# A gate's loop over groups: top-two search and marks of one group placed ahead of ranks and one-hot rows of the group before it

## The chip, the cores and the metric

The kernel runs on one core of a Trainium2 chip. The metric is device time in microseconds of one execution, the median of several.

## What is computed

Four blocks follow each other on x, 16 x 128 tokens of width 128 (float32), each added to x and each taking a layer norm of x: a one-head cross-attention with a context of width 96, a mixture of experts with 8 experts, a cross-attention with 16 heads, and a second mixture of experts. The change lies in the gate of the last block:

```python
def _ffn(x, wi, bi, wo, bo):
    return jax.nn.selu(x @ wi + bi) @ wo + bo
gate_logits = _ffn(xf, gate_wi, gate_bi, gate_wo, gate_bo)   # 2048 tokens x 128, hidden 512
topv, topi = jax.lax.top_k(gate_logits, 2)
topv = topv / jnp.sum(topv, axis=-1, keepdims=True)
onehot = (topi[..., None] == jnp.arange(E)).astype(x.dtype)  # E = 8 experts
w = jnp.einsum('nk,nke->ne', topv, onehot)
h = jax.nn.selu(jnp.einsum('nh,ehf->enf', xf, exp_wi) + exp_bi[:, None, :])
out_e = jnp.einsum('enf,efh->enh', h, exp_wo) + exp_bo[:, None, :]
out = jnp.einsum('enh,ne->nh', out_e, w)
```

A gate logit is one of 128 numbers of a token, and only the two largest count; where one of the two has an index over 7, it chooses no expert. So few tokens choose an expert at all, and the kernel gathers those that do into 256 slots, 32 for each expert.

## The kernel before

Each engine has a program of its own, and all order between engines is by semaphores written by hand; on one engine the instructions run in the order in which the code issues them. The 16 tiles of 128 tokens form four groups of four (G = 4, GT = 4). The first three blocks fill the time to about 380 us. Then comes the gate, with these steps for a group g:

- Hidden layer. TensorE multiplies each of four chunks (`gate_hidden` of its program, line 590: one call into `mm`, line 457, two records of 128x512 in the trace). ScalarE takes exp and relu of each chunk (lines 1094 and 1095), and the vector engine combines them (`gate_selu`, line 1409). The hidden values of even and odd groups lie in two sets of buffers, `hid` and a part of `pb`.
- Logits. TensorE runs 16 products, each two records of 128x128 (lines 829 to 840), into bank ps7 (for the last two tiles of the last group into ps0), and counts `D_l` up after every second tile. Ahead of them it waits for the four selus of this group (`D_selu`) and for `D_glog` to reach g: the vector engine must have read the logits of group g-1 out of the bank.
- Top two. `gate_top` (line 1412) reads the bank and adds the bias (line 1416, into `glog`, which the trace names `w`; this counts `D_glog`), and `find_top` takes the eight largest and their indices of each tile (lines 1173 and 1176).
- Marks. `mark` (line 1423) casts the indices, compares them with 0 to 7 and adds the two results to `here` (lines 1426 to 1431, counting `E_here`). GpSimd sums `here` over the tiles of a group (`count_earlier`, lines 427 to 433, counting `E_earlier`).
- Ranks. TensorE counts with small products how many earlier tokens chose each expert (`rank_rows`, line 781, counting `E_rank`), for which it waits for `E_here` of that group and `E_earlier` of the one before. `place_rows` (line 1442) turns the count into ranks (lines 1448 and 1450) and, in `make_pick`, into one-hot rows `pick`, 128x1024 (line 1439, counting `E_pick`; the trace names this tile `qk`).
- Gather. TensorE multiplies the kept tokens by `pick` (`gather`, line 806: twelve records of 128x256). It waits for `E_pick`.

TensorE's order in this stage: hidden 0; then hidden 1, logits 0; then hidden 2, logits 1; then three transposes of the last tiles (line 823), which ScalarE copies back (line 1106), hidden 3, ranks 0, logits 2, gather 0; then ranks 1, logits 3, gather 1; and after the loop ranks 2, gather 2, two rounds of transposes of `pick` (line 852), ranks 3, the total, a transpose, gather 3, a transpose. The loop over experts follows, whose number of rounds is read from memory; here it is one. ScalarE copies the transposed rows (line 1117). SyncE stores x at the end.

The vector engine's order is in the loop below, where the change is. `link` (line 229) makes the engine wait for its own last instruction.

Of the kernel before, what the change touches and what calls it, by code (L numbers as in the profile page):

```python
# [43 lines left out]
def stretch(ap, axis, n):  # L44

    return ap.broadcast_to([n if k == axis else m for k, m in enumerate(ap.shape)])


def build(nc, x, ctxT, Wq0, bq0, Wk0, bk0, Wv0, bv0, Wg, W1, W2, Wq1, Wk1, Wv1, Wo1, bo1,
          gwi, gbi, gwo, gbo, ewi, ebi, ewo, ebo, out):  # L50
    with ExitStack() as stack:
# [5 lines left out]
        def sem(name):  # L57
            if name not in sems:
                sems[name] = stack.enter_context(nc.semaphore(name))
            return sems[name]  # L60

        def wait(eng, name, n):

            if not isinstance(n, int) or n > 0:
                eng.wait_ge(sem(name), n)
# [134 lines left out]
        def gate_chunk(n):  # L200


            g, f = n // F1, (0, 2, 3, 1)[n % F1]
            return g, f, ps[f]

        def logits_bank(g, t):

            return ps[0 if g == G - 1 and t >= GT // 2 else 7]
# [10 lines left out]
        def chunk_buffer(buffers, n):  # L219

            return buffers[n % 2][:, F0 * (n // 2 % 2):F0 * (n // 2 % 2 + 1), :]

        class Chain:
# [5 lines left out]
            def link(self, instruction, carried=False):  # L229

                self.n += 1
                instruction.then_inc(self.sem, 1)
                self.eng.wait_ge(self.sem, self.base + self.n)
                if carried and not isinstance(self.base, int):
                    carry_wait(self.eng)
# [906 lines left out]
        def _(dve):  # L1142
# [27 lines left out]
            def find_top(values, v=top, i=topi, n=GT):  # L1170

                for t in range(n):
                    last = dve.max(v[:, t, :], values(t))
                link(last, carried=True)
                for t in range(n):
                    last = dve.max_index(i[:, t, :], v[:, t, :], values(t))
                link(last)
# [225 lines left out]
            def gate_selu(n):  # L1403

                u, e = chunk_buffer(act_u, n), chunk_buffer(act_e, n)
                dve.wait_ge(sem("D_u"), n + 1)
                g, f, _ = gate_chunk(n)
                wait(dve, "D_l", 2 * (g - 1))
                dve.scalar_tensor_tensor(hidD[g % 2][f].rearrange("p (a n) -> p a n", a=F0), e, SELU_ALPHA, u,
                                         ALU.min, ALU.add).then_inc(sem("D_selu"), 1)  # L1410

            def gate_top(g, first=0, n=GT):

                dve.wait_ge(sem("D_l"), 2 * g + (first + n) // 2)
                some = slice(first, first + n)
                dve.scalar_tensor_tensor(glog[g % 2][:, some, :], logits_bank(g, first)[:, some, :], SELU_SCALE,
                                         stretch(gbor[:].unsqueeze(1), 1, n), ALU.mult, ALU.add)\
                    .then_inc(sem("D_glog"), 1)
                dve.wait_ge(sem("D_glog"), g + 1 + first // 2)
                tiles = slice(GT * g + first, GT * g + first + n)  # L1420
                find_top(lambda t: glog[g % 2][:, first + t, :], topD[:, tiles, :], topiD[:, tiles, :], n)

            def mark(g):

                tiles = slice(GT * g, GT * (g + 1))
                link(dve.tensor_copy(topfD[:, tiles, :], topiD[:, tiles, 0:2]))
                for k in range(2):
                    last = dve.tensor_tensor(is_k[:, k, tiles, :], stretch(iota[:].unsqueeze(1), 1, GT),
                                             stretch(topfD[:, tiles, k:k + 1], 2, E8), ALU.is_equal)
                link(last)  # L1430
                dve.tensor_tensor(here[:, tiles, :], is_k[:, 0, tiles, :], is_k[:, 1, tiles, :], ALU.add)\
                    .then_inc(sem("E_here"), 1)
                dve.wait_ge(sem("E_here"), g + 1)
# [8 lines left out]
            def place_rows(g):  # L1442

                tiles = slice(GT * g, GT * (g + 1))
                dve.wait_ge(sem("E_rank"), g + 1)
                if g == G - 1:
                    dve.wait_ge(sem("E_total"), 1)
                link(dve.scalar_tensor_tensor(rank[:, tiles, :], ranks_bank(g).rearrange("p (t e) -> p t e", e=E8), 1.0,
                                              here[:, tiles, :], ALU.add, ALU.mult))
                link(dve.tensor_copy(rankb[:, tiles, :], rank[:, tiles, :]))  # L1450
                make_pick(g)
# [15 lines left out]
            for g in range(1, G):  # L1467
                for f in range(F1):
                    gate_selu(F1 * g + f)
                if g >= 2:  # L1470
                    place_rows(g - 2)
                gate_top(g - 1)
                mark(g - 1)

            gate_top(G - 1, 0, GT // 2)
            place_rows(G - 2)
# [92 lines left out]
```

## Time and profile before

| | us |
|---|---|
| runs shown | 454.26, 453.51, 451.10 |
| median | 453.51 |
| profiled execution, its own time | 454.02 |
| its span, first to last instruction | 452.3 |
| mean granted TensorE clock | 0.981 of full |
| busy: TensorE matmul / VectorE / ScalarE / GpSimd | 413.3 / 318.8 / 251.4 / 103.7 |

The profiled execution lies 0.5 us above the median; 1.7 us of its time lie outside its span. PE is the matmul of TensorE, PEld its weight loads, DVE the vector engine, ACT ScalarE, POOL GpSimd. Times in rows are microseconds from the start of the span. The end of a matmul in the trace is modelled.

### The profile page before, as it was taken

The numbers are of one execution on the slowest core, as the hardware profiler recorded it, in microseconds if no ns is written. First come the engines' busy times: TensorE is split into PE (matmuls) and PEld (weight loads), VectorE is DVE, ScalarE is ACT, GpSimd is POOL, SyncE is SP. The second block draws the span as 40 slices with busy tenths as digits, with TensorE's granted clock in tenths as the row PEclk, the third lists the DMA queues.
The fourth block names the chain that finished last, engine by engine and source line by source line (L and its number), as shares of the span: only waits on it lengthen the run. The fifth ranks groups of instructions, "written<-read, shape, count | busy, mean of one in ns | idle before, by whom it ended". The sixth has DMA issues, their size and how long they took to land.

```text
span 452.3 us, 10093 instructions
## 1 busy us (share of the span) xinstructions
PE 413.3 (91%) x3512; PEld 352.0 (78%) x3512; DVE 318.8 (70%) x941; ACT 251.4 (56%) x705; POOL 103.7 (23%) x185
## 2 busy tenths in 40 slices
PE   2989999999979979999999999999999898977797
PEld 1758998988979968888888888888888775757576
DVE  2355766676666467788888888888887786748664
ACT  1554443443424356688767678777678665840323
POOL 1440010010121541221324332233431126202200
PEclk9989999999989988999999999999999999999999
DMA  6910002700000000000000000000000000000003
GB/s 186 322 48 17 2 1 78 312 0 17 0 0 1 10 1 2 10 1 3 11 1 10 1 6 7 2 2 0 1 3 1 1 2 2 1 1 0 1 2 94
DMA packets 8410, 13.16 MB, mean 29 GB/s; under 512 B 1288, under 2 KB 6768, under 8 KB 7856
## 3 DMA queue, kind: packets, MB, share of 16 engines
q1 hardware_dynamic: 8368, 12.61, 8.5%
q8 instruction: 25, 0.41, 0.4%
q14 instruction: 17, 0.14, 0.1%
HBM read 11.56 MB, written 1.05 MB: 28 GB/s over the span
## 4 chain that ended last, share of the span: by engine, by line
PE 54%; issue 25%; ACT 10%; DVE 8%; POOL 1%; DMA 1%; SPq 1%; POOLq 0%; DVEq 0%; ACTq 0%
PE ps L457 46%; ACT pb L1019 9%; PE ps L605 6%; DVE qk L1439 1%; DVE qk L1356 1%; DMA bv0r<-in_bv 1%; DVE xng L1167 1%; SPq L262 1%; DVE qT L1356 1%; ACT pb L1117 1%; POOL rstd L356 1%; DVE kT L1356 0%; DVE xs L1271 0%; PE ps L852 0%; PE ps L657 0%
## 5 line engine op out<-in xcount | busy, mean ns | idle before, releaser
L356 POOL TENSOR_TENSOR rstd<-var,neghalf 128x4 f32<-128x4 f32 x29 | 29.4, 1015 | 236.8 <-DVE var L1161 236.8
L1019 ACT ACTIVATE pb<-ps,nmax 128x128 f32<-128x128 f32 x256 | 78.8, 396 | 3.1 <-DVE nmax L1324 3.1
L457 PEld LDWEIGHTS ps<-w,hid 128*128 128x128 f32 x512 | 63.2, 195 | 3.3 <-issue 0.7
L457 PE MATMUL ps<-w,hid 128*128 128x128 f32 x512 | 63.8, 279 | 0.5 <-DVE xs L1271 0.5
L970 ACT ACTIVATE hid<-ps 128x512 f32<-128x512 f32 x64 | 37.9, 597 | 42.7 <-PE ps L457 39.9
L1271 DVE SCALAR_TENSOR_TENSOR xs<-ps,w,xs 128x128 f32 (+1 forms) x128 | 36.0, 344 | 28.0 <-PE ps L457 25.8
L1347 DVE TENSOR_TENSOR pb<-pb,psums 128x512 f32<-128x512 f32 x64 | 48.5, 758 | 2.2
L1324 DVE TENSOR_REDUCE nmax<-ps 128x4 f32<-128x512 f32 x64 | 41.2, 686 | 9.9 <-PE ps L457 9.9
L1011 ACT COPY pb<-ps 128x512 f32<-128x512 f32 x48 | 26.8, 590 | 31.1 <-PE ps L605 31.1
L605 PE MATMUL ps<-ident,pb 128*128 128x128 f32 x256 | 36.1, 284 | 0.5 <-DVE pb L1347 0.5
L457 PE MATMUL ps<-pb,v 128*64 128x128 f32 x512 | 35.2, 279 | 1.4 <-DVE pb L1331 1.4
L457 PEld LDWEIGHTS ps<-pb,v 128*64 128x64 f32 x512 | 27.5, 137 | 7.1 <-issue 3.4
L605 PEld LDWEIGHTS ps<-ident,pb 128*128 128x128 f32 x256 | 28.1, 143 | 5.4 <-DVE pb L1347 1.5
L1019 ACT ACTIVATION_READ_ACCUMULATOR pb<-ps,nmax 128x1 f32 x128 | 32.1, 251 | 0.0
L457 PE MATMUL ps<-wo,headsT 128*128 128x128 f32 x256 | 31.3, 275 | 0.7 <-issue 0.7
L457 PEld LDWEIGHTS ps<-wo,headsT 128*128 128x128 f32 x256 | 29.8, 192 | 0.9 <-issue 0.9
L457 PE MATMUL ps<-xTh,w1h 128*128 128x512 f32 x64 | 29.2, 456 | 0.2 <-DVE xTl L1249 0.2
L1336 DVE TENSOR_REDUCE psums<-pb 128x4 f32<-128x512 f32 x32 | 22.0, 686 | 8.0 <-ACT pb L1019 7.5
L1117 ACT COPY pb<-ps 128x1024 bf16<-128x1024 bf16 x8 | 7.6, 1022 | 34.0 <-PE ps L852 34.0
L457 PE MATMUL ps<-xTl,w1h 128*128 128x512 f32 x64 | 26.0, 406 | 0.0
L457 PE MATMUL ps<-xTh,w1l 128*128 128x512 f32 x64 | 25.8, 404 | 0.0
L457 PE MATMUL ps<-qk 64*128 64x128 f32 x256 | 19.5, 293 | 4.6 <-ACT pb L1019 4.6
(239 smaller groups left out, 876.4 us busy)
## 6 DMA issues: line engine op xcount, KB each, us to landing
w<-in_W SPq DMA_DIRECT2D x2, 1024.0 KB, 9.3
ewis<-in_ewi SPq DMA_DIRECT2D x1, 2048.0 KB
ewos<-in_ewo SPq DMA_DIRECT2D x1, 2048.0 KB
xs<-in_x SPq DMA_DIRECT2D x4, 256.0 KB, 11.3
out_x<-xs SPq DMA_DIRECT2D x4, 256.0 KB, 2.9
ctxg<-in_ctxT SPq DMA_DIRECT2D x4, 192.0 KB, 2.9
ctxg<-in_ctxT SPq DMA_DIRECT2D x7, 96.0 KB, 2.1
wq<-in_Wq SPq DMA_DIRECT2D x1, 512.0 KB, 8.9
```

The costliest lines, as they stand in the source:

```text
L356: pool.tensor_tensor(rstd[:], var[:], neghalf[:], ALU.pow).then_inc(sem("ln_rstd"), 1)
L457: return pe.matmul(dst, lhsT, rhs, start=start, stop=stop)
L605: last = pe.transpose(ps[4 + a][:, h, :], prob[2 * u + a][:, h, :], ident[:])
L970: last = act.activation(hidB[e % 2][f], ps[F0 * (e % 2) + f][:].rearrange("p t n -> p (t n)"), ACT.Relu)
L1011: act.copy(probT[2 * u + a][:], ps[4 + a][:]).then_inc(sem(f"C_pT{u}{a}"), 1)
L1019: last = act.activation(prob[2 * u + a][:, h, :], ps[2 + a][:, h, :], ACT.Exp, bias=nmax[2 * u + a][:, h:h + 1], accum_out=psums[2 * u + a ...
L1117: act.copy(pickT[:, GT * q:GT * (q + 1), :, :], bank).then_inc(sem("E_pickT"), 1)
L1271: last = dve.scalar_tensor_tensor(xt, ps[4 + e % 2][:, t:t + 1, :], tile(GT * g + t, w0)[:, 0, e:e + 1], xt, ALU.mult, ALU.add)
L1324: dve.tensor_reduce(nmax[2 * u + a][:], ps[2 + a][:], AX.X, ALU.max, negate=True)\
L1336: link(dve.tensor_reduce(psums[2 * u][:], prob[2 * u][:], AX.X, ALU.add))
L1347: dve.tensor_tensor(prob[k][:], prob[k][:], stretch(psums[k][:].unsqueeze(2), 2, P), ALU.mult)\
L1356: dve.tensor_scalar((kT, qT)[b % 2][(b // 2 + 1) % 2][:, 6:8, :, :], ps[1][:].rearrange("p (c j) n -> p c j n", j=2), (1.0, DH ** -0.5)[b ...
```

## The change

In the loop over g of the vector engine's program, `gate_top(g - 1)` and `mark(g - 1)` stand ahead of `place_rows(g - 2)`. This concerns g = 2 and g = 3 (for g = 1 there is no `place_rows`). No instruction is added or removed, and no other engine's program is touched.

```diff
             for g in range(1, G):
                 for f in range(F1):
                     gate_selu(F1 * g + f)
+                gate_top(g - 1)
+                mark(g - 1)
                 if g >= 2:
                     place_rows(g - 2)
-                gate_top(g - 1)
-                mark(g - 1)
```

## Rows read from the trace of the kernel before

**Rows 1.** The page: busy time, and TensorE's clock in 40 slices of the span.

```profile
PE 413.3 (91%) x3512; PEld 352.0 (78%) x3512; DVE 318.8 (70%) x941; ACT 251.4 (56%) x705; POOL 103.7 (23%) x185
...
PEclk9989999999989988999999999999999999999999
```

**Rows 2.** Chain of waits that ended last: start, us, what.

```profile
402.11 0.20 DVE rank L1448
...
403.77 0.61 DVE w L1416
404.39 0.14 issue
404.52 6.87 PE ps L457 x49
...
413.08 0.61 DVE w L1416
...
437.01 10.76 PE ps L457 x144
```

**Rows 3.** Timeline of TensorE: start, us, line, out<-in, count [idle before <-releaser].

```profile
393.66 3.73 PE L457 MATMUL ps<-gwos,pb 128*128 128x128 f32 x32
...
398.29 3.70 PE L457 MATMUL ps<-xT_all,gwis 128*128 128x512 f32 x8 [0.57 <-ACT xT_all L1106]
...
401.85 0.22 PE L457 MATMUL ps<-here,onesb 128*128 128x24 bf16 x3
404.52 5.44 PE L457 MATMUL ps<-gwos,hid 128*128 128x128 f32 x32 [2.45 <-DVE w L1416]
409.80 1.47 PE L457 MATMUL ps<-qk,w 128*128 128x256 bf16 x12
411.11 0.18 PE L457 MATMUL ps<-here,beforeb 128*128 128x32 bf16 x1
...
413.83 3.81 PE L457 MATMUL ps<-gwos,pb 128*128 128x128 f32 x32 [2.45 <-DVE w L1416]
417.47 1.47 PE L457 MATMUL ps<-qk,w 128*128 128x256 bf16 x12
418.78 0.18 PE L457 MATMUL ps<-here,beforeb 128*128 128x32 bf16 x1
...
420.88 1.48 PE L457 MATMUL ps<-qk,w 128*128 128x256 bf16 x12 [1.83 <-DVE qk L1439]
```

**Rows 4.** Stretches of 1 us; columns PE, PEld, DVE, ACT, POOL busy, clock, DMA share, GB/s.

```profile
405.00:406.00 1.00, 1.00 (x10) 1.00 (x10) 0.97 (x8) 0.00 (x0) 0.00 (x0) 0.91 0.09 16
406.00:407.00 1.00, 1.00 (x7) 1.00 (x6) 0.93 (x6) 0.00 (x0) 0.00 (x0) 0.50 0.00 0
...
409.00:410.00 1.00, 1.00 (x10) 0.98 (x9) 0.78 (x2) 0.00 (x0) 0.24 (x1) 0.88 0.00 0
...
412.00:413.00 1.00, 0.00 (x0) 0.00 (x0) 1.00 (x2) 0.00 (x0) 0.00 (x0) 1.00 0.00 0
...
419.00:420.00 1.00, 0.05 (x3) 0.00 (x0) 0.77 (x3) 0.00 (x0) 0.00 (x0) 1.00 0.00 0
```

**Rows 5.** Timeline of the vector engine, same columns as rows 3.

```profile
394.00 2.75 DVE L1409 SCALAR_TENSOR_TENSOR hid<-act_e,qk 128x512 f32<-128x512 f32 x4
402.11 0.19 DVE L1448 SCALAR_TENSOR_TENSOR rank<-ps,here 128x32 f32<-128x32 f32 x1 [5.36 <-PE ps L457]
...
403.69 0.68 DVE L1416 SCALAR_TENSOR_TENSOR w<-ps,gbor 128x512 f32<-128x512 f32 x1
...
407.03 0.19 DVE L1431 TENSOR_TENSOR here<-is_k 128x32 bf16<-128x32 f32 x1
407.26 2.52 DVE L1409 SCALAR_TENSOR_TENSOR pb<-act_e,qk 128x512 f32<-128x512 f32 x4
411.41 0.19 DVE L1448 SCALAR_TENSOR_TENSOR rank<-ps,here 128x32 f32<-128x32 f32 x1 [1.64 <-PE ps L457]
...
413.00 0.68 DVE L1416 SCALAR_TENSOR_TENSOR w<-ps,gbor 128x512 f32<-128x512 f32 x1
...
416.57 0.42 DVE L1416 SCALAR_TENSOR_TENSOR w<-ps,gbor 128x256 f32<-128x256 f32 x1
...
419.16 0.19 DVE L1448 SCALAR_TENSOR_TENSOR rank<-ps,here 128x32 f32<-128x32 f32 x1 [0.99 <-PE ps L457]
```

**Rows 6.** Timeline of ScalarE: the last relu of the gate's hidden layer.

```profile
403.46 0.73 ACT L1095 ACTIVATE qk<-ps,gbic 128x512 f32<-128x512 f32 x1
```

**Rows 7.** Timeline of GpSimd: the sums of marks of groups 0 and 1.

```profile
394.84 0.53 POOL L429 TENSOR_TENSOR earlier<-some 128x8 bf16<-128x8 bf16 x1
407.37 0.65 POOL L427 TENSOR_TENSOR some<-here 128x16 bf16<-128x16 bf16 x1 [12.00 <-DVE here L1431]
...
408.71 0.53 POOL L433 TENSOR_TENSOR earlier<-earlier,some 128x8 bf16<-128x8 bf16 x1
```


## The prediction

> **What bounds the kernel now.** I read the page first. TensorE's matmuls are busy 91% of the span and the vector engine 70%; the clock is a little below full in a few slices only [rows 1]. So time is won by taking idle time or half clock from TensorE. The change touches one stage, the gate's loop, and there I read the chain of waits. Twice in this stage the chain leaves TensorE for the vector engine: it goes from the matmuls to the rank of group 0 at 402.11, through cast and one-hot rows to the read of the logits (`w`, line 1416) at 403.77, and back to TensorE at 404.52; the same again up to the read of the logits at 413.08 [rows 2].
>
> TensorE's timeline shows the two holes: 2.45 us ahead of logits 2 (404.52) and 2.45 us ahead of logits 3 (413.83), both released by the read `w` of the vector engine, that is by `D_glog` [rows 3]. Before the first hole TensorE ended ranks 0 at 401.85 + 0.22 = 402.07. The logits bank is a single one, and logits 2 can't be written before the vector engine has read logits 1 out of it.
>
> The vector engine's timeline shows why that read is late. Its four selus of group 2 end at 394.00 + 2.75 = 396.75, then it is idle 5.36 us until ranks 0 come at 402.11 [rows 5]. In that idle time logits 1 were ready: they end at 393.66 + 3.73 = 397.39 [rows 3]. Their read is queued behind `place_rows(0)`, which waits for ranks 0; these are queued on TensorE behind hidden 3. In the next turn the vector engine stands idle 1.64 us before rank 1 at 411.41, and again the read of logits 2 comes behind it [rows 5].
>
> There is a third cost. The 1 us stretches show the granted clock at 0.91, then 0.50, then 0.88 of full between 405 and 410 us: the lower of its two levels, 1.2 GHz for 2.4 [rows 4]. It falls some 1.3 us after TensorE has come back from the first hole. Logits 2 take 5.44 us there, against 3.81 for logits 3 and 3.73 for logits 1, at full clock, with the same 32 records [rows 3].
>
> **The change part by part.** It moves instructions of one engine and adds, removes and resizes none. DMAs aren't touched, and neither are the programs of TensorE, ScalarE, GpSimd and SyncE. The vector engine's own waits change place. I set up both engines' new times from the rows, in order. The unit costs are distances between starts:
>
> - `place_rows`: 403.69 - 402.11 = 1.58, and again 413.00 - 411.41 = 1.59 [rows 5].
> - top two and marks of a whole group: 407.26 - 403.69 = 3.57, and again 416.57 - 413.00 = 3.57 [rows 5].
> - four selus in a row: 2.52 [rows 5].
> - logits at full clock: 417.47 - 413.83 = 3.64 [rows 3].
> - gather: 411.11 - 409.80 = 1.31, and 418.78 - 417.47 = 1.31. Ranks: about 0.25 [rows 3].
>
> *Turn g = 2.* The read of logits 1 now starts at about 397.43, as soon as they end; top and marks are done at 397.43 + 3.57 = 401.00. All of it lies in the 5.36 us of idle time, at no cost to anyone. `place_rows(0)` still starts at 402.11, since ranks 0 haven't moved, and ends at 403.69. The selus of group 3 start there and not at 407.26; the last relu that they need ends at 403.46 + 0.73 = 404.19 [rows 6], so they don't wait for it and end at 403.69 + 2.52 = 406.21.
>
> On TensorE `D_glog` is long there when ranks 0 end. Logits 2 start at 402.07 and take 3.64 at full clock: 405.71. Gather 0 needs the one-hot rows of 403.7 and has them: 407.02.
>
> *Turn g = 3.* Ranks 1 need the marks of group 1 (401.0) and the sum over group 0 (394.84 + 0.53 = 395.37 [rows 7]): 407.02 to 407.27. Logits 3 need the selus (406.21) and the read of logits 2. That read starts after the selus at 406.21 (logits 2 ended at 405.71), takes 0.68 [rows 5], and is done at 406.89. So logits 3 start at 407.27 with 0.4 us to spare, and end at 410.91.
>
> The vector engine goes on with top and marks of group 2 to 406.21 + 3.57 = 409.78, then `place_rows(1)` to 411.37. Here the change puts 3.57 us ahead of one-hot rows for which ranks are ready at 407.3. Logits 3 cover nearly all of it: gather 1 could start at 410.91 and starts at about 411.45, 0.5 us late. That is what is late next. Gather 1 and ranks 2 take 1.31 + 0.28: 413.04.
>
> *Behind the loop.* The first half of the last logits occupies the vector engine from 411.37 for about 1.6 us, to 412.97, just ahead of ranks 2. `place_rows(2)` starts at 413.04 + 0.09 = 413.13; before, it started at 419.16 with the same engines waiting the same way (the 0.99 us of idle time shrinks to 0.16) [rows 5]. The sums that ranks 2 need (GpSimd, done at 408.71 + 0.53 = 409.24 [rows 7], 2.0 us after the marks of 407.22) now follow the marks of 401.0, so they are early too. From here all work is the same as before and moves as a whole.
>
> **The sum.** 419.16 - 413.13 = 6.03 us. By terms: 2.45 + 2.45 for the holes, 5.28 - 3.64 = 1.64 for the half clock (5.28 from 404.52 to 409.80), less 0.5 for gather 1. The profiled execution has 454.02, so 448.0 by its own time. It lies 0.5 us above the median of 453.51; from the median I get 447.5 us, 1.3% less. A measurement of this kernel can tell about 1% from no change (4.5 us).
>
> **Bounds.** Of the terms the clock is the least sure. If the first hole doesn't cost half clock in every run, the median of before holds less than 1.64 of it, and the gain is 4.4. The 411.45 and 413.04 lean on a vector engine without a gap from 402.11 to 412.97. I have rows for each of its instructions; what they don't show is these instructions beside the other matmuls, and the two rows of each kind differ by 0.01. A gain beyond 6.0 would need before runs with a second stretch at half clock, some 1.6 more: 445.9.
>
> **The rivals.** *The clock falls elsewhere.* The hole of 2.45 ahead of logits 3 cost no clock: it stays 1.00 at 412 to 413, and so it does around the hole of 1.83 at 420.88 [rows 3, 4]. So of three holes one brought the lower level. After the change the last hole (1.83, before gather 2) is still there, shifted by 6 us. If the clock falls after it, up to 1.64 is given back: 447.5 + 1.6 = 449.1. For it: the length is near that of the two others. Against: in these rows it didn't happen there. The Trainium skill, "TensorE: Matmul & The Clock Gate", Part 1, says that the monitor behind the clock runs free of the kernel, so that its effect varies from run to run. By that rule the same hole may cost in one run and not in another; that one of two equal holes here cost clock agrees with it.
>
> *The second hole stays.* Logits 3 have 0.4 us to spare. If the vector engine's block 402.1 to 406.9 (place, selus, read) runs late by more, each us comes through. With a whole hole of 2.45 left it is 449.9 or 450.0. Against it: all durations are from rows.
>
> *The one-hot rows come too late; slower.* In both turns 3.57 us of top and marks now stand ahead of one-hot rows. Where nothing hides that, the gathers on TensorE and all behind them wait 2 x 3.57 = 7.1, for 2 x 2.45 = 4.9 won: 2.2 us slower, 455.7. It decides where ranks are ready before the read of the logits begins and TensorE has less than 3.57 us of other work: in turn 2 ranks would have to end before 397.4 in place of 402.07, in turn 3 logits 3 would have to be much shorter than 3.64. For it: exactly that costs 0.5 in my sum. Against it: the idle 5.36 and the 3.64 of cover.
>
> *TensorE at half clock for long; also slower.* It needs more than 6 us of full-clock work done at half clock, for instance more than half of the 10.76 us of matmuls from 437.01 on [rows 2]. Nothing near that follows a hole in this stage.
>
> **How the numbers follow.** Forecast 447.5: 0.60, with 446.0 to 448.9 as its own range. Clock falls elsewhere or the clock term is missing, 449.1: 0.20. Second hole stays, 450: 0.14. One-hot rows too late, 455.7: 0.04; long half clock, around 454 to 457: 0.02. Faster by over 1% (below 449.0): nearly all of the first case and half of the second, 0.68. Within 1%: the rest of these, the second hole and the slower rivals, whose 454 to 457 are within 1% too, 0.29. Slower by over 1% (above 458.0): the far end of a long half clock, and what I don't see, 0.03. The range is 445.6 to 450.8; it takes in the second and third case.
>
> **What would show it.** Right, if in the profile of after: the read `w` of group 1 starts about 397.4, in the vector engine's former idle time; logits 2 start within 0.3 us of ranks 0 and take 3.7 at clock 1.00; gather 0, ranks 1 and logits 3 follow without a hole; gather 1 waits about 0.5 for one-hot rows; the rank of group 2 comes at about 413.1; and everything behind has its old distances. Wrong, if a hole over 0.5 us stands ahead of logits 3, if gather 1 waits a microsecond or more, or if the clock row shows 0.50 after 413.

## The result and the profile after

The changed kernel takes 446.71 us (median), the kernel before 453.47 in the same comparison; the ratio is 0.9869, with an interval of [0.9831, 0.9907]. The forecast was 447.5, a ratio of 0.9868 to the 453.51 shown then. One run among all that follow, of `ranks_early_filled` (671.26 us at a mean clock of 0.563), is in a slower state and is left out of that kernel's ratio. The profiled execution takes 447.09 us, its span is 445.4, 6.9 less than the 452.3 of before. The page shows TensorE's instructions unchanged in number, and its share of the span a point higher than before [rows 1]:


```profile
span 445.4 us, 10094 instructions
...
PE 410.2 (92%) x3512; PEld 349.2 (78%) x3512; DVE 318.7 (72%) x941; ACT 251.0 (56%) x705; POOL 103.2 (23%) x185
```


The vector engine's timeline in the loop, from the selus of group 2 on (start, us, engine and line, tiles, idle time and its releaser in brackets):


```profile
393.08 2.75 DVE L1409 SCALAR_TENSOR_TENSOR hid<-act_e,qk 128x512 f32<-128x512 f32 x4
396.52 0.69 DVE L1416 SCALAR_TENSOR_TENSOR w<-ps,gbor 128x512 f32<-128x512 f32 x1 [0.69 <-PE ps L457]
...
399.87 0.19 DVE L1431 TENSOR_TENSOR here<-is_k 128x32 bf16<-128x32 f32 x1
401.27 0.19 DVE L1448 SCALAR_TENSOR_TENSOR rank<-ps,here 128x32 f32<-128x32 f32 x1 [1.21 <-PE ps L457]
...
402.85 2.49 DVE L1409 SCALAR_TENSOR_TENSOR pb<-act_e,qk 128x512 f32<-128x512 f32 x4
405.26 0.69 DVE L1416 SCALAR_TENSOR_TENSOR w<-ps,gbor 128x512 f32<-128x512 f32 x1
...
408.60 0.19 DVE L1431 TENSOR_TENSOR here<-is_k 128x32 bf16<-128x32 f32 x1
408.83 0.19 DVE L1448 SCALAR_TENSOR_TENSOR rank<-ps,here 128x32 f32<-128x32 f32 x1
...
410.43 0.41 DVE L1416 SCALAR_TENSOR_TENSOR w<-ps,gbor 128x256 f32<-128x256 f32 x1
...
412.26 0.19 DVE L1448 SCALAR_TENSOR_TENSOR rank<-ps,here 128x32 f32<-128x32 f32 x1 [0.24 <-PE ps L457]
```


The read `w` of logits 1 has gone from behind the rank at 402.11 to a place ahead of it, 396.52; of the 5.36 us of idle time [rows 5] 0.69 and 1.21 are left, around the top two and the marks. From the rank of group 0 to that of group 2 it is 412.26 - 401.27 = 10.99 us, where it was 419.16 - 402.11 = 17.05. I call this distance D below. It holds 6.06 of the 6.9. Behind it nothing changed: 445.4 - 412.26 = 33.14 us from the rank of group 2 to the end, and 452.3 - 419.16 = 33.14 before.

TensorE's timeline in the same stretch:


```profile
397.38 3.70 PE L457 MATMUL ps<-xT_all,gwis 128*128 128x512 f32 x8 [0.57 <-ACT xT_all L1106]
...
400.92 0.18 PE L457 MATMUL ps<-here,beforeb 128*128 128x32 bf16 x1
...
401.02 3.82 PE L457 MATMUL ps<-gwos,hid 128*128 128x128 f32 x32
404.67 1.47 PE L457 MATMUL ps<-qk,w 128*128 128x256 bf16 x12
405.98 0.18 PE L457 MATMUL ps<-here,beforeb 128*128 128x32 bf16 x1
...
406.11 3.82 PE L457 MATMUL ps<-gwos,pb 128*128 128x128 f32 x32
410.56 1.48 PE L457 MATMUL ps<-qk,w 128*128 128x256 bf16 x12 [0.64 <-DVE qk L1439]
411.88 0.18 PE L457 MATMUL ps<-here,beforeb 128*128 128x32 bf16 x1
...
413.99 1.48 PE L457 MATMUL ps<-qk,w 128*128 128x256 bf16 x12 [1.83 <-DVE qk L1439]
```


Both holes of 2.45 [rows 3] are gone: logits 2 and logits 3 show no idle time and take 3.82 each. In their place there is 0.64 ahead of gather 1, for the one-hot rows of group 1. The hole of 1.83 ahead of gather 2 is as it was. Stretches of 1 us (PE, PEld, DVE, ACT, POOL busy, clock, DMA share, GB/s) show the clock at 1.00 where it had been 0.50 [rows 4], and so it is in every stretch from 396 us to the end:


```profile
403.00:404.00 1.00, 1.00 (x11) 1.00 (x10) 1.00 (x2) 0.27 (x1) 0.00 (x0) 1.00 0.00 0
...
407.00:408.00 1.00, 1.00 (x12) 1.00 (x11) 1.00 (x7) 0.00 (x0) 0.00 (x0) 1.00 0.00 0
...
413.00:414.00 1.00, 0.01 (x1) 0.02 (x2) 1.00 (x2) 0.00 (x0) 0.00 (x0) 1.00 0.00 0
```


What of the 6.9 lies outside D is 402.11 - 401.27 = 0.84 us, all of it ahead of the changed lines: the last products of the gate's hidden layer start at 397.38, 0.91 before those of before (398.29) [rows 3]. No instruction there differs. The shift is 0.4 at 122 us and 0.6 at 164 already: an instruction of one layer norm starts at 122.03 and, before, at 122.42, and a maximum of the attention at 164.21 and at 164.81. In a second profile of the changed kernel the rank of group 0 comes at 401.77, 0.34 ahead of 402.11 and not 0.84. So this part is a difference of executions, not of kernels.

### The profile page after: what moved, and what is told of

The parts are those of the page before. It is cut to its first block, busy times and chain, and to the rows that moved or that the text cites. A ratio compares the mean times of both kernels' runs of the same rounds, so it can differ in the third digit from the quotient of the medians.

```text
span 445.4 us, 10094 instructions
## 1 busy us (share of the span) xinstructions
PE 410.2 (92%) x3512; PEld 349.2 (78%) x3512; DVE 318.7 (72%) x941; ACT 251.0 (56%) x705; POOL 103.2 (23%) x185
## 4 chain that ended last, share of the span: by engine, by line
PE 52%; issue 26%; ACT 10%; DVE 9%; POOL 1%; DMA 1%; SPq 1%; DVEq 0%; POOLq 0%; ACTq 0%
PE ps L457 44%; ACT pb L1019 9%; PE ps L605 6%; DMA bv0r<-in_bv 1%; DVE qk L1356 1%; DVE qk L1439 1%; DVE xng L1167 1%; SPq L262 1%; DVE qT L1356 1%; ACT pb L1117 1%; DVE pb L1409 1%; POOL rstd L356 1%; DVE kT L1356 0%; DVE xs L1271 0%; PE ps L852 0%
```

## The experiments

Each kernel is judged by D in its profile, 17.05 before and 10.99 after, and by its ratio to the kernel before; `own_bank_new_order` and the two kernels `extra_max` have one execution each and so no ratio. D in the second profile of the changed kernel is 412.77 - 401.77 = 11.00.

**1. One turn at a time.** `only_turn2` has the new order for g = 2 alone, `only_turn3` for g = 3 alone:

```diff
+                if g == 3:                 # only_turn2; in only_turn3 the two numbers are exchanged
+                    place_rows(g - 2)
                 gate_top(g - 1)
                 mark(g - 1)
-                if g >= 2:
+                if g == 2:
                     place_rows(g - 2)
```

> The new order in turn g = 2 only; in turn g = 3 place_rows(1) stands ahead of the top two and marks of group 2 again. Measure: the distance D from the rank of group 0 to the rank of group 2 on the vector engine, 17.05 us before and 10.99 after. Theory (each turn's read of the logits, queued behind the ranks, makes its own hole on TensorE; the clock's fall follows the first hole): logits 2 follow ranks 0 without a hole at clock 1.00, the hole ahead of logits 3 stays at 2.4, gather 1 doesn't wait. Logits 3 start 7.5 after the rank of group 0, D = 12.8, so 4.2 less than before, ratio 0.991. Rival (the fall of the clock belongs to the stage and not to the first hole): the clock falls after the hole ahead of logits 3, D = 14.5, ratio 0.994.

> The new order in turn g = 3 only. Theory: the hole of 2.45 ahead of logits 2 and the half clock after it stay, the hole ahead of logits 3 goes. Marks of group 2 and then the one-hot rows of group 1 end when logits 3 end, so gather 1 doesn't wait. D = 14.6, ratio 0.9945. With only_turn2 the two gains add to 6.7, some 0.6 more than both together (6.06), which is the wait of gather 1. Rival (the one-hot rows behind the marks cost as much as the hole): D near 17.

`only_turn2`: D is 413.13 - 400.36 = 12.77, the ratio 0.9927 [0.989, 0.9964]. TensorE's timeline:


```profile
400.11 3.82 PE L457 MATMUL ps<-gwos,hid 128*128 128x128 f32 x32
...
407.79 3.81 PE L457 MATMUL ps<-gwos,pb 128*128 128x128 f32 x32 [2.45 <-DVE w L1416]
```


The first hole went and the second stayed, with its old length, and the clock stays 1.00 in all the stretches of 1 us from 396 to 424.

`only_turn3`: D is 416.18 - 401.29 = 14.89, the ratio 0.9964 [0.9942, 0.9986]. TensorE's timeline:


```profile
403.70 5.44 PE L457 MATMUL ps<-gwos,hid 128*128 128x128 f32 x32 [2.45 <-DVE w L1416]
...
410.41 3.82 PE L457 MATMUL ps<-gwos,pb 128*128 128x128 f32 x32
...
414.48 1.48 PE L457 MATMUL ps<-qk,w 128*128 128x256 bf16 x12 [0.25 <-DVE qk L1439]
```


Logits 2 take the same 5.44 as before. So the half clock comes with the hole ahead of logits 2, and turn 2 holds both. The gains are 4.28 and 2.16, together 6.44, against 6.06 for the two at once. I expected 6.7; 0.25 of the difference is a wait of gather 1 that this kernel has too, since its logits 2 end late and the marks of group 2 with them.

**2. The bank and not the order.** `own_bank_old_order` keeps the order of before and removes what made TensorE wait: logits 2 go into a bank that is free.

```diff
-            return ps[0 if g == G - 1 and t >= GT // 2 else 7]
+            return ps[5 if g == 2 else 0 if g == G - 1 and t >= GT // 2 else 7]
...
+                if g == 2:
+                    pe.wait_ge(sem("E_bT"), 1)
-                wait(pe, "D_glog", g)
+                wait(pe, "D_glog", min(g, G - 2) if g != 2 else 0)
```

> The order of before, but logits of group 2 go into bank ps5, which is free then: TensorE waits neither for the read of logits 1 ahead of logits 2 nor for that of logits 2 ahead of logits 3. Theory (the bank makes the wait, but what the change gives is the vector engine's idle time filled): logits 2 follow ranks 0 at once at full clock; then TensorE waits for the marks of group 1 (about 1.4 us behind gather 0 less nothing, ranks 1 near 5.2 after the rank of group 0) and for the selus of group 3, which end 7.7 after it, a hole of about 2.2 ahead of logits 3; ranks 2 wait for the marks of group 2. D = 14.4, ratio 0.994. Rival (the shared bank is the whole cost): D near 11, as after.

> The new order together with the bank ps5 for logits 2, so that logits 3 don't wait for their read. Theory (with the new order the read of logits 2 comes 0.2 ahead of need, and the vector engine is the bound): nothing moves, D = 11.0. Rival (the shared bank still costs something that the rows don't show as idle time): D at most 10.7.

D is 415.63 - 401.27 = 14.36; the ratio is 0.9933 [0.9901, 0.9964]. TensorE's timeline:


```profile
401.09 3.82 PE L457 MATMUL ps<-gwos,hid 128*128 128x128 f32 x32
...
409.00 3.84 PE L457 MATMUL ps<-gwos,pb 128*128 128x128 f32 x32 [2.27 <-DVE pb L1411]
...
417.36 1.86 PE L457 MATMUL ps<-qk,w 128*128 128x256 bf16 x12 [3.06 <-DVE qk L1441]
```


Logits 2 follow ranks 0 at once, as in the changed kernel, and yet 3.37 of the 6.06 us are missing. Of the 3.37, 2.89 are there when logits 3 start (409.00 - 401.27 = 7.73 after the rank of group 0, where it was 406.11 - 401.27 = 4.84): a hole of 2.27 stands ahead of them, released by the selus, and one of 0.22 ahead of ranks 1. The hole of 3.06 ahead of gather 2, for one-hot rows, lies behind D. Behind it the clock is at 0.50 for some 3 us from 418 on, and again from 431 on, and the span of this profile is 451.2, only 1.1 less than before. The shared bank passes the vector engine's lateness on; taken away, the lateness reaches TensorE by another semaphore. With the new order the own bank moves nothing: `own_bank_new_order` has D = 412.21 - 401.21 = 11.00. It is the use of the vector engine's 5.36 us of idle time that counts.

**3. Is the clock's fall the hole's work?** `filled_old_order` leaves the order and all waits of before and gives TensorE products of no use to do in the two holes, into the free bank:

```diff
+                if g >= 2:
+                    if g == 2:
+                        pe.wait_ge(sem("E_bT"), 1)
+                    for i in range(10):
+                        mm(ps[5][:, i % 4, :], gwos[:, i % F1, :], gwos[:, 0, :])
                 pe.wait_ge(sem("D_selu"), F1 * (g + 1))
                 wait(pe, "D_glog", g)
```

> The order of before, with 10 products of no use (20 records of 128x128, about 2.3 us at full clock) into the free bank ps5 ahead of logits 2 and again ahead of logits 3. The waits stay, only TensorE is busy in them. Theory (the clock fell because TensorE stood idle): logits 2 take 3.8 in place of 5.4 at clock 1.00, D = 17.05 - 1.64 = 15.4, ratio 0.996. Rival (the clock's fall has nothing to do with the hole): logits 2 or their neighbours still run at 0.50 for some 3 us, D = 17 or more.

D is 417.07 - 401.65 = 15.42; logits 2 take 3.81 at clock 1.00. In the profile that is 1.63 us less than before, as expected. The ratio, 0.9976 [0.9951, 1.0001], doesn't set it apart from no change.


```profile
401.47 2.48 PE L457 MATMUL ps<-gwos 128*128 128x128 f32 x20
404.06 3.81 PE L457 MATMUL ps<-gwos,hid 128*128 128x128 f32 x32
```

```profile
406.00:407.00 1.00, 1.00 (x11) 1.00 (x11) 0.86 (x6) 0.00 (x0) 0.09 (x1) 1.00 0.00 0
```


Could the clock have stayed up by chance in this one profile? The other profiles speak against it: there are 14 in this case, the two in which TensorE stands idle ahead of logits 2 (before and `only_turn3`) have the half clock in them, and the 12 in which it doesn't have 1.00. The 6.06 are thus 1.63 of clock and 4.43 of order.

**4. How far the cover reaches.** Two kernels repeat the four searches for the eight largest, 0.90 us of the vector engine, between marks and ranks, one in turn 2 and one in turn 3:

```diff
                 gate_top(g - 1)
                 mark(g - 1)
+                if g == 2:                 # 3 in extra_max_turn3
+                    tiles = slice(GT * (g - 1), GT * g)
+                    for t in range(GT):
+                        last = dve.max(topD[:, GT * (g - 1) + t, :], glog[(g - 1) % 2][:, t, :])
+                    link(last)
```

> The new order, and in turn g = 2 the four searches for the eight largest of group 1 (line 1173) once more between its marks and place_rows(0): the same values again, 0.90 us of the vector engine. Theory (in this turn 1.21 us of idle time is left ahead of the rank of group 0): the idle time shrinks to 0.3, no engine behind it starts later, D = 11.0 as after. Rival (the one-hot rows behind the marks bound the turn): D = 11.9.

> The new order, and the same four searches once more, of group 2, in turn g = 3 ahead of place_rows(1). Theory (from the rank of group 0 to gather 1 the vector engine bounds the stage): gather 1 waits 0.64 + 0.90 = 1.54, D = 11.9. Rival (TensorE bounds it, and the vector engine has slack): D stays within 0.3 of 11.0.

In turn 2 it is free: D = 412.79 - 401.79 = 11.00, the idle time ahead of rank 0 is 0.30:


```profile
401.79 0.19 DVE L1448 SCALAR_TENSOR_TENSOR rank<-ps,here 128x32 f32<-128x32 f32 x1 [0.30 <-PE ps L457]
```


In turn 3 it is paid in full: D = 410.74 - 398.85 = 11.89, gather 1 waits 1.53. TensorE's wait and the vector engine's rank in the latter:


```profile
409.04 1.49 PE L457 MATMUL ps<-qk,w 128*128 128x256 bf16 x12 [1.53 <-DVE qk L1439]
```

```profile
407.31 0.19 DVE L1448 SCALAR_TENSOR_TENSOR rank<-ps,here 128x32 f32<-128x32 f32 x1
```


So the rival of the one-hot rows that come late is a real mechanism. In turn 3, where gather 1 already waits 0.64, the 0.90 cost 0.90. In turn 2 they cost nothing; that the cost would start there beyond the 1.21 us of idle time follows from the rows and was not tested.

**5. A version without the vector engine's idle time.** `ranks_early` lets TensorE compute ranks 0 and 1 sooner (in banks ps4 and ps5, those of group 3 and the total in ps0), so that they are there when the vector engine is free. Cut to its core:

```diff
+                    rank_rows(0)                      # TensorE, ahead of hidden 3
...
-                if g >= 2:
-                    rank_rows(g - 2)
+                if g == 2:
+                    rank_rows(1)
+                if g == 3:
+                    gather(1, 2)
...
+            gather(G - 2, G - 1)                      # behind ranks 3 and the total
...
-                if g >= 2:
-                    place_rows(g - 2)                 # vector engine
+                if g == 2:
+                    place_rows(0)
+                    place_rows(1)
...
             gate_top(G - 1, 0, GT // 2)
-            place_rows(G - 2)
             gate_top(G - 1, GT // 2, GT // 2)
             mark(G - 1)
+            place_rows(G - 2)
             place_rows(G - 1)
```

> Takes the vector engine's last idle pieces (1.21 ahead of rank 0, 0.24 ahead of rank 2, 0.60 ahead of rank 3) out: TensorE computes ranks 0 ahead of hidden 3 and ranks 1 ahead of logits 2, in banks of their own, the vector engine places groups 0 and 1 one behind the other in turn 2, gather 1 goes ahead of logits 3, and at the end top two and marks of group 3 come ahead of place_rows(2) and (3). Theory (the vector engine's work from the read of logits 1 to the last one-hot rows is the bound): it works without a gap, and the distance from the read of logits 1 to the copy xc, 24.27 after (396.52 to 420.79), becomes 22.4; about 1.9 us less than after, near 444.9 us, ratio to before 0.983. Rival (TensorE becomes the bound when the vector engine's idle time is gone, or its clock falls in the holes that are left): the distance stays within 0.7 of 24.3.

The ratio is 0.9891 [0.9857, 0.9924], no better than the changed kernel. The distance from the read of logits 1 to the copy `xc` is 421.25 - 397.65 = 23.60 in place of 24.27: 0.67 won of 1.87. The vector engine did as intended: its last ranks start 18.62 us after the read (416.27 - 397.65), against 20.29 (416.81 - 396.52). But TensorE got two new holes, 1.51 ahead of ranks 3 and 1.30 ahead of gather 2, and the clock fell in the second of them, so that gather 2 took 2.74 in place of 1.48:


```profile
416.42 2.74 PE L457 MATMUL ps<-qk,w 128*128 128x256 bf16 x12 [1.30 <-DVE qk L1441]
```

```profile
416.00:417.00 1.00, 0.58 (x3) 0.43 (x4) 0.93 (x4) 0.00 (x0) 0.00 (x0) 0.62 0.00 0
417.00:418.00 1.00, 1.00 (x7) 0.72 (x5) 1.00 (x2) 0.00 (x0) 0.00 (x0) 0.50 0.06 16
```


Two kernels put work into these holes. `ranks_early_bias_ahead` moves the two bias products of the experts' hidden layer there, which the chain needs anyway; `ranks_early_filled` has useless products of full size in the same two places. `bias_ahead` is the changed kernel with the bias products in the hole ahead of gather 2, and `after_again` the changed kernel beside them.

```diff
             transpose_pick(0, 1)
+            hidden_bias(0)        # ranks_early_filled: for i in range(4): mm(ps[1][:, i, :], gwos[:, i, :], gwos[:, 0, :])
             rank_rows(G - 1)
             count_rows()
+            hidden_bias(1)        # the same
...
-                hidden_bias(0)    # at the head of the loop over rounds; stays in ranks_early_filled
-                hidden_bias(1)
...
                     transpose_pick(c + 1, q)
+                    if q in (1, 2):
+                        hidden_bias(q - 1)
```

> The changed kernel once more, for comparison with the two beside it. Theory: 446.7 us, ratio 0.987, and the distance from the read of logits 1 to the first record of the experts' hidden layer on TensorE 25.78 (396.52 to 422.30), with D = 11.0.

> The new order; the two bias products of the experts' hidden layer (1.95 us of TensorE, of no dependence on the gate) move from behind the last transposes into the hole of 1.83 ahead of gather 2. Theory (a hole is worth what useful work is put in it): gather 2 starts at most 0.2 later, the hidden layer starts as soon as xc is copied, 0.9 earlier; the distance from the read of logits 1 to the first record of the hidden layer is 24.9, and the clock doesn't fall between; about 445.8 us, ratio 0.985. Rival (they cost at the end of the loop what they give at its start): the distance shrinks, the span doesn't.

> ranks_early with the two bias products in its two holes (1.51 ahead of ranks 3, 1.30 ahead of gather 2). Theory (ranks_early lost its gain to the lower clock, which followed these holes): the clock stays 1.00 from ranks 3 to the hidden layer, gather 2 takes 1.5 in place of 2.74, and the distance from the read of logits 1 to the first record of the hidden layer is 23.0; about 444 us, ratio 0.980. Rival (the clock falls in this stage whatever fills the holes): 0.50 again for some 3 us, distance 24.2.

> ranks_early with products of no use in its two holes, and the bias products left behind the last transposes: 4 products each time (8 records of 128x128, 0.9 us) into the free bank ps1, in the places where ranks_early_bias_ahead has the bias products of 8 rows, which took 0.97 us each and after which the clock still fell. Theory (what the clock follows is how much the array is given, not only whether TensorE has an instruction: products of 8 of 128 rows counted for little): the clock stays 1.00 from 412 to 421, gather 2 takes 1.5 in place of 2.7, the distance from the read of logits 1 to the copy xc is 22.4, and the time some 1.2 us below that of ranks_early. Rival (the clock falls at this place with any filling): 0.50 for some 3 us after ranks 3, distance 23.6.

| | ratio to before | read of logits 1 to end of span | clock behind ranks 3 |
|---|---|---|---|
| `after_again` | 0.9885 [0.9854, 0.9916] | 48.9 | 1.00 |
| `bias_ahead` | 0.9876 [0.9841, 0.9911] | 48.7 | 1.00 |
| `ranks_early` | 0.9891 [0.9857, 0.9924] | 49.0 | 0.50 |
| `ranks_early_bias_ahead` | 0.9843 [0.9814, 0.9873] | 48.1 | 0.50 |
| `ranks_early_filled` | 0.9842 [0.9814, 0.987] | 47.4 | 1.00 |

`bias_ahead` won 1.0 us to the start of the hidden layer (419.33 - 394.57 = 24.76, against 422.80 - 397.03 = 25.77) and gave 0.9 back behind it, where its products of the next round and a wait of 0.56 for GpSimd's weights stand: its rival was right. In `ranks_early_bias_ahead` my expectation failed: from the read of logits 1 to the first record of the hidden layer it is 421.43 - 397.33 = 24.10, where the theory had 23.0 and the rival 24.2. Its holes are 0.46 and 0.24, and still the clock fell:


```profile
412.82 1.12 PE L457 MATMUL ps<-ebir,bin_of 8*128 8x512 f32 x2
414.40 0.19 PE L457 MATMUL ps<-here,beforeb 128*128 128x32 bf16 x1 [0.46 <-DVE here L1435]
...
416.10 2.74 PE L457 MATMUL ps<-qk,w 128*128 128x256 bf16 x12 [0.24 <-DVE qk L1443]
```

```profile
416.00:417.00 1.00, 0.90 (x5) 0.65 (x6) 0.93 (x4) 0.00 (x0) 0.00 (x0) 0.50 0.00 0
```


In `ranks_early_filled` the holes are 0.56 and 0.30, no shorter, and the clock stayed:


```profile
414.19 1.11 PE L457 MATMUL ps<-gwos 128*128 128x128 f32 x8
...
416.13 1.14 PE L457 MATMUL ps<-gwos 128*128 128x128 f32 x8
417.56 1.48 PE L457 MATMUL ps<-qk,w 128*128 128x256 bf16 x12 [0.30 <-DVE qk L1445]
```

```profile
418.00:419.00 1.00, 1.00 (x13) 0.90 (x12) 1.00 (x1) 0.00 (x0) 0.00 (x0) 1.00 0.06 16
```


Gather 2 takes 1.48 in place of 2.74, and the distance to `xc` is 421.41 - 398.80 = 22.61 (22.4 expected). The products in the holes differ in the rows of the array that they use, 8 or 128, and also in their number and shape (two records of 8x512 or eight of 128x128), so which of these matters isn't shown. My reason for the fall in `ranks_early`, idle time alone, doesn't hold. The ratios of the two best, 0.9843 and 0.9842, lie below both of the changed kernel, 0.9869 and 0.9885, but the intervals overlap: that they beat it by some 0.3 to 0.4% is likely and not shown. The profile of `ranks_early_filled` has 1.5 us less from the read to the end.

## Why the prediction was right

- The holes, 2 x 2.45: both went, and `only_turn2` and `only_turn3` show that each turn removes its own. Right.
- The half clock, 1.64: `filled_old_order` gives 1.63 with the order untouched. Right in the profiles. The other runs have only a mean clock each, which doesn't say where the clock was low. Of the 23 runs of before beside experiments 1 to 3, 17 had a mean clock of 0.981, three of 0.985 and three of 0.989; the six of the changed kernel three of 0.988, two of 0.985 and one of 0.981. The steps are of 0.004, which is 1.8 us in 450, about what one such stretch at half clock costs; so most runs of before have at least one more of them than most of the changed kernel. The Trainium skill, "TensorE: Matmul & The Clock Gate", Part 1, has the monitor run free of the kernel, so that its effect varies from run to run; by that rule these mean clocks would differ between runs of one kernel, and they do.
- Gather 1, 0.5 late: 0.64 of idle time in the row, and 410.56 - (406.11 + 3.64) = 0.81 in the sum's own measure, for its 0.54. The step "ranks: about 0.25" was mis-sized, twice. From start to start ranks 0 take 401.02 - 400.92 = 0.10 and ranks 1 406.11 - 405.98 = 0.13, so TensorE is earlier than my sum has it and waits longer, while D, which the vector engine sets here, is the same.
- Logits 3 with 0.4 to spare: the read of logits 2 is done at 405.26 + 0.69 = 405.95 and logits 3 start at 406.11, so 0.16 was left. From the rank of group 0 on, logits 3 start 4.84 later and not 5.16 (of the 0.32 between, 0.27 are the two ranks), and the read is done 4.68 later and not 4.78. It made no difference, as `own_bank_new_order` shows, but it was most of the margin on which the second rival hung.
- The vector engine's block from rank 0: 10.99 for 11.02. `place_rows` 1.58 and 1.60, top two and marks 408.83 - 405.26 = 3.57, selus 2.41 from start to start. My 2.52 for them was no distance of starts, as the list of unit costs has it, but the time to the end of the last one [rows 5]; the 0.11 too much made up for 0.07 too little behind `place_rows(1)`, where the rank of group 2 came 412.26 - 410.43 = 1.83 later and not 1.76.
- What follows the loop moves as a whole: 33.14 and 33.14. Right.
- The second rival (a hole stays) and the fourth (half clock for long) were seen in no profile of the changed kernel. The third, late one-hot rows, is the term of gather 1 in the sum, and experiment 4 shows where it acts. The first, a clock that falls behind another hole, didn't come in the two profiles of the changed kernel, but in `own_bank_old_order` (after the hole of 3.06) and in `ranks_early`. It is what such a change risks: of the 1.87 us that `ranks_early` was to win it won 0.67, and `ranks_early_filled`, with the clock up, 24.27 - 22.61 = 1.66.

The median came out 0.8 us under the forecast, within the spread of the runs (445.76 to 449.27). That part is luck. Three of the six runs have a mean clock of 0.988, above the 0.985 of the profile, and they are the three fastest. Where the mean clocks are one step apart, the sum is met: in the comparison with `after_again`, all four runs of the changed kernel have 0.985 and a median of 447.63, the six of ten runs of before that have 0.981 a median of 453.62, and the difference is 6.0.

## What to carry to other kernels

Where an engine waits in its queue for one producer while input of another is ready, put the ready work ahead of the wait. Price it by the time that the waiting item is put off less what covers it: 3.57 us cost nothing in one turn and 0.64 in the other. Look for the lateness before removing the wait that shows it; a bank of its own for the logits gave 2.7 us of 6.1, since the late engine stayed late. And a hole on TensorE can cost twice, once by its length and once by the clock behind it: of the three holes before, one did.

## What the runs showed of the hardware

TensorE's granted clock went to its lower level, 1.2 GHz, for some 3 us behind the hole of 2.45 us ahead of logits 2 (before, `only_turn3`), and not behind the hole of the same length ahead of logits 3 (before, `only_turn2`). More surprising: it also fell with idle pieces of 0.46 and 0.24 only, where TensorE had been given products of 8 rows, transposes and small rank products, and stayed at 2.4 GHz with 0.56 and 0.30 idle and products of 128 rows in the place of those of 8. That is one profile each, in which the place of the stage within the execution differs by 1.5 us. The mean clocks of their other runs (with 8 rows 0.981 in three of five; with 128 rows 0.985 or 0.988 in all four that the comparison holds) can't settle it: the profiled run of `ranks_early_filled` has 0.981 too, with full clock in this stage. What it is in such work that the clock follows stays open.

Ahead of the gate the instructions of all kernels are the same, and yet the low stretches differ from execution to execution. TensorE's clock in 40 slices of the span, first of `ranks_early_filled`, then of `bias_ahead`:


```profile
PEclk9979999999989996999999999999999999999999
```

```profile
PEclk9999999999989998999999999999999999999999
```


The first has half clock from 28 us for twice the usual 3 us, from 130 and from 168, again for twice as long; the second only from 126 and from 167, 3 us each. Their mean clocks are 0.981 and 0.992, with no fall behind 200 us in either. So a mean clock of one run says little of one stage.
